# Attention maxima kept in four places instead of eight, scores issued between projections, and filler products before the experts

## The edit

`mxb` has four places for each head and query tile: one for a whole bank of four key blocks (which is reduced to one number in place of four), one for pairs of blocks (reduced as 256 keys), one for the mixed bank and one for the diagonal. The join reads 128 numbers of a partition in place of 256. In the lead-in the first chunk of scores goes ahead of the first projection and the second between the two, with VectorE's work in the same order; the number of chunks in each round stays. After the products that sort the tokens, TensorE runs 13 products of 512 columns into PSUM bank 5, whose result nothing reads; nothing waits for them.

```diff
--- before.py
+++ after.py
@@ -28,6 +28,7 @@
 NORM_EPS = 1e-4
 LORA_SCALE = 0.5
 BRANCH = 0.5
+STAY_BUSY = 13
 LOWEST = -3.0e38
 HEADS = 16
 G4 = 4
@@ -271,7 +272,7 @@
         v_all = sb("v_all", [P, NT, C], F32)
         yraw = sb("yraw", [P, NCH, CW], F32)
         rden = sb("rden", [P, NCH, DIAG, 4], F32)
-        mxb = sb("mxb", [P, 2, 4, QT, QT], F32)
+        mxb = sb("mxb", [P, 2, 4, QT, 4], F32)
         mx = sb("mx", [P, 2, 4, QT], F32)
         nm = sb("nm", [4 * QT, 3, P], F32)
         nm_parts = sb("nm_parts", [4 * QT, 3, P], BF16)
@@ -419,6 +420,11 @@
 
         PV_BANK = 4
 
+        def leading(n):
+
+            m = n - NQK // 2
+            return range(m * PAIRS // (NQK // 2), (m + 1) * PAIRS // (NQK // 2)) if m >= 0 else ()
+
         def stored(eng, n):
 
             for b in range(min(n, PARTS_RING)):
@@ -616,13 +622,12 @@
                             bv_all[:].unsqueeze(1).broadcast_to([P, G4, C]), ALU.add).then_inc(v_got, 1)
 
         def attention_dve(v, moments, normalise):
-            def qk_rest(n):
-                for w in range(2):
-                    v.wait_ge(hi_got, n * 2 + (w + 1))
-                    if n > 0:
-                        v.wait_ge(parts_done, n * 2 + (w - 1))
-                    v.scalar_tensor_tensor(out=rf[:, w, :], in0=ps[:, 2 + w, :], scalar=b_qkv[:, w:w + 1], in1=parts[:, n % PARTS_RING, w, 0, :],
-                                           op0=ALU.add, op1=ALU.subtract).then_inc(rest_got, 1)
+            def qk_rest(n, w):
+                v.wait_ge(hi_got, n * 2 + (w + 1))
+                if n > 0:
+                    v.wait_ge(parts_done, n * 2 + (w - 1))
+                v.scalar_tensor_tensor(out=rf[:, w, :], in0=ps[:, 2 + w, :], scalar=b_qkv[:, w:w + 1], in1=parts[:, n % PARTS_RING, w, 0, :],
+                                       op0=ALU.add, op1=ALU.subtract).then_inc(rest_got, 1)
 
             def join_maxima(b, q):
                 v.wait_ge(ring_free, item("pair", b, q, 2 * PAIRS - 1) + 1)
@@ -645,15 +650,15 @@
                     v.wait_ge(ring_put, item("pair", b, q, n) + 1)
                     bank, to = ps[:, ring_bank("pair", b, q, n), :], mxb[:, q % 2, h]
                     if kind < HB:
-                        ins, outs = bank.rearrange("p (j k) -> p j k", k=P), to[:, HB + kind, 0:HB]
+                        ins, outs = bank, to[:, HB + kind, 0:1]
                     elif kind < HB + NCH:
                         c = kind - HB
-                        ins, outs = bank.rearrange("p (i k) -> p i k", k=P), to[:, HB * c:HB * (c + 1), QT - 1]
+                        ins, outs = bank.rearrange("p (i k) -> p i k", k=P), to[:, HB * c:HB * (c + 1), 3]
                     elif kind == HB + NCH + 2:
-                        ins, outs = bank.rearrange("p (i k) -> p i k", k=P), to[:, 1:QT:2, QT - 2]
+                        ins, outs = bank.rearrange("p (i k) -> p i k", k=P), to[:, 1:QT:2, 2]
                     else:
                         i = MAX_BANKS[kind][0][0]
-                        ins, outs = bank.rearrange("p (i j k) -> p i j k", i=2, k=P), to[:, i:i + HB + 1:HB, HB:HB + 2]
+                        ins, outs = bank.rearrange("p (i k) -> p i k", i=2), to[:, i:i + HB + 1:HB, 1]
                     v.tensor_reduce(outs, ins, AX_X, ALU.max).then_inc(ring_free, 1)
 
             def maxima(b, q, k):
@@ -683,15 +688,19 @@
                     normalise(1, g - 1)
             v.memset(mxb[:], LOWEST).then_inc(mx_clear, 1)
             v.wait_ge(mx_clear, 1)
-            share = [k * PAIRS // (NQK // 2) for k in range(NQK // 2 + 1)]
             for n in range(NQK):
                 if n in (NCH, 2 * NCH):
                     normalise(1, n // NCH + 1)
                 take_value(v, n)
-                qk_rest(n)
-                if n >= NQK // 2:
-                    for k in range(share[n - NQK // 2], share[n - NQK // 2 + 1]):
-                        maxima(0, 0, k)
+                lead = leading(n)
+                for k in lead[0:2]:
+                    maxima(0, 0, k)
+                qk_rest(n, 0)
+                for k in lead[2:3]:
+                    maxima(0, 0, k)
+                qk_rest(n, 1)
+                for k in lead[3:]:
+                    maxima(0, 0, k)
             for k in range(EARLY):
                 maxima(0, 1, k)
 
@@ -743,11 +752,10 @@
                     mm = pe.matmul(ps[:, PV_BANK, a * C:(a + 1) * C], zT[:, t * P:(t + 1) * P], w_all[:, 2 * C:3 * C], start=True, stop=True)
                 mm.then_inc(v_mul, 1)
 
-            def project(n):
-                for w in range(2):
-                    if n > 0:
-                        pe.wait_ge(rest_got, n * 2 + (w - 1))
-                    pe.matmul(ps[:, 2 + w, :], w_all[:, w * C:(w + 1) * C], zT[:, n * CW:(n + 1) * CW], start=True, stop=True).then_inc(qk_put, 1)
+            def project(n, w):
+                if n > 0:
+                    pe.wait_ge(rest_got, n * 2 + (w - 1))
+                pe.matmul(ps[:, 2 + w, :], w_all[:, w * C:(w + 1) * C], zT[:, n * CW:(n + 1) * CW], start=True, stop=True).then_inc(qk_put, 1)
 
             def ring_wait(kind, b, q, n):
 
@@ -848,10 +855,13 @@
                         next(tr)
                 pe.wait_ge(zt_got, NG + n + 1)
                 value(n)
-                project(n)
-                if n >= NQK // 2:
-                    for k in range(share[n - NQK // 2], share[n - NQK // 2 + 1]):
+                lead = leading(n)
+                for w in range(2):
+                    for k in lead[w:w + 1]:
                         max_scores(0, 0, k)
+                    project(n, w)
+                for k in lead[2:]:
+                    max_scores(0, 0, k)
             pe.wait_ge(rest_got, 2 * NQK)
             for k in range(EARLY):
                 max_scores(0, 1, k)
@@ -1356,6 +1366,9 @@
                     mm = pe.matmul(ps[:, 4, 0:2 * NT], slot_hot[:, a, :], tile_val[:, a, :, :].rearrange("p v c -> p (v c)"),
                                    start=(a == 0), stop=(a == NT - 1))
                 mm.then_inc(tokens_put, 1)
+                for _ in range(STAY_BUSY):
+                    pe.matmul(ps[:, 5, :].rearrange("p (a k) -> p a k", k=P), ones_bf[:], ones_bf[:].unsqueeze(1).broadcast_to([P, G4, P]),
+                              start=True, stop=True)
 
             def experts(f):
                 base = f * NV
```

## The program it belongs to

```python
def ffn(x, ...):                       # 8 experts, 128 -> 512 -> 128, top 1
    xr = x @ wg_red.T
    gates = softmax(xr @ unit_rows(wg).T)
    for e in range(8):
        mask = (argmax(gates) == e)[:, None]
        h = gelu(x @ w1[e] + b1[e], approximate=False)
        out = out + mask * (h @ w2[e] + b2[e])
    return out * max(gates)[:, None]

def attn(x, ...):                      # 16 heads, head width 8
    q, k, v = split(lora_linear(x, w_attn, b_attn, la_attn, lb_attn))
    att = softmax(where(causal, q @ k.T / sqrt(8), -inf))
    return lora_linear(att @ v, w_proj, b_proj, la_proj, lb_proj)

x = x + 0.5 * ffn(layernorm(x))
x = x + attn(layernorm(x))
x = x + 0.5 * ffn(layernorm(x))
```

## Baseline

| | |
|---|---|
| time, median of 3 | 768.69 us (768.25 to 768.77) |
| the profiled execution | 767.49 us, its span 765.8 us |
| PE (TensorE) busy | 643.8 us, 84% |
| DVE (VectorE) busy | 555.0 us, 72% |
| ACT (ScalarE) busy | 464.2 us, 61% |
| POOL (GpSimd) busy | 311.9 us, 41% |

### Profiler output for the unedited kernel

How to read it: one execution, slowest core, us unless ns; L and a number is a source line. 1 busy time by engine, 2 the same in 40 slices (tenths; PEclk the granted TensorE clock), 3 DMA queues, 4 the chain that set the end, 5 groups by cost and what they waited for, 6 DMA issues and landing times.

```text
span 765.8 us, 21075 instructions
## 1 busy us (share of the span) xinstructions
PE 643.8 (84%) x7426; PEld 372.5 (49%) x7426; DVE 555.0 (72%) x1306; ACT 464.2 (61%) x862; POOL 311.9 (41%) x525
## 2 busy tenths in 40 slices
PE   2569998376649999999999999999999887479996
PEld 1259998242313443344334433343334336269996
DVE  6654443777778999999999999999999109554442
ACT  3415554372317778777877787777787774415553
POOL 5047775342212342234222432244223313057775
PEclk9859999686858999999999999999999999769999
DMA  9853311968320111012101110111010003233311
GB/s 290 217 132 104 90 54 39 227 197 289 126 87 1 52 54 39 17 51 53 44 13 51 53 52 4 51 54 51 13 43 5 5 2 111 79 98 105 86 52 40
DMA packets 61618, 59.94 MB, mean 78 GB/s; under 512 B 9242, under 2 KB 49034, under 8 KB 61517
## 3 DMA queue, kind: packets, MB, share of 16 engines
q1 hardware_dynamic: 56396, 45.74, 20.9%
q0 software_dynamic: 5120, 12.85, 5.8%
HBM read 34.74 MB, written 23.73 MB: 76 GB/s over the span
## 4 chain that ended last, share of the span: by engine, by line
PE 60%; DVE 24%; ACT 4%; issue 4%; DMA 3%; POOL 3%; POOLq 0%; SPq 0%; DVEq 0%; ACTq 0%
DVE mxb L657 15%; PE ps L827 13%; PE ps L1382 10%; PE ps L1394 9%; PE ps L784 9%; PE ps L808 6%; PE ps L778 2%; PE ps L837 2%; DVE stats L1113 2%; PE ps L750 2%; ACT arena L577 2%; POOL arena L537 1%; PE ps L1356 1%; PE ps L743 1%; PE ps L1374 1%
## 5 line engine op out<-in xcount | busy, mean ns | idle before, releaser
L657 DVE TENSOR_REDUCE mxb<-ps 128x4 f32<-128x512 f32 x576 | 357.6, 683 | 24.9 <-PE ps L784 20.4
L577 ACT ACTIVATE arena<-ps 128x1024 f32<-128x1024 f32 (+3 forms) x384 | 297.3, 815 | 89.8 <-PE ps L808 84.8
L827 PE MATMUL ps<-arena 128*32 128x256 f32 (+3 forms) x3072 | 183.5, 336 | 5.0 <-POOL arena L537 3.9
L1289 ACT ACTIVATE arena<-ps,arena 128x128 f32<-128x128 f32 x312 | 89.2, 369 | 104.5 <-PE ps L1382 104.5
L537 POOL TENSOR_SCALAR_AFFINE_SELECT arena<-arena 128x256 f32<-128x256 f32 x256 | 101.7, 407 | 119.6 <-ACT arena L577 117.0
L784 PE MATMUL ps<-arena 56*128 56x128 bf16 (+2 forms) x1280 | 116.8, 270 | 22.4 <-DVE mxb L657 18.6
L808 PE MATMUL ps<-arena 59*128 59x512 bf16 (+3 forms) x768 | 121.3, 330 | 5.9 <-ACT arena L577 3.7
L827 PEld LDWEIGHTS ps<-arena 128*32 128x32 f32 x3072 | 67.3, 108 | 83.1 <-issue 69.1
L784 PEld LDWEIGHTS ps<-arena 56*128 56x128 bf16 x1280 | 43.7, 95 | 100.6 <-DVE mxb L657 78.7
L1042 POOL DMA_INDIRECT arena<-rows_d,token x64 | 65.2, 1019 | 66.4 <-DVE token L1198 47.5
L1244 DVE SCALAR_TENSOR_TENSOR arena<-ps,arena 128x128 f32 (+1 forms) x78 | 27.4, 351 | 87.8 <-PE ps L1396 87.8
(11 more groups left out here) (153 smaller groups left out, 578.2 us busy)
## 6 DMA issues: line engine op xcount, KB each, us to landing
arena<-k_d SPq DMA_DIRECT2D x32, 224.0 KB
arena<-q_d SPq DMA_DIRECT2D x224, 32.0 KB
k_d<-arena SPq DMA_DIRECT2D x16, 384.0 KB, 3.8
rows_d<-z_sb SPq DMA_DIRECT2D x8, 544.0 KB, 5.6
q_d<-arena SPq DMA_DIRECT2D x8, 384.0 KB, 3.7
x_sb<-in_L_attn_x_dram SPq DMA_DIRECT2D x4, 512.0 KB, 5.9
w_sb<-in_L_ffn_w_dram SPq DMA_DIRECT2D x1, 2048.0 KB, 8.9
rows_d<-in_L_attn_x_dram SPq DMA_DIRECT2D x1, 2048.0 KB, 21.1
```

Source lines behind the costliest of these rows:

```text
L577: act.activation(prob[:, t % PRING, g, :, 0:n], ps[:, 2 * g:2 * g + 2, 0:n], ACT.Exp, scale=SCALE).then_inc(exp_done[g], 1)
L657: v.tensor_reduce(outs, ins, AX_X, ALU.max).then_inc(ring_free, 1)
L827: mm = pe.matmul(ps[32 * h:32 * h + 32, PV_BANK, CW - n + lo:CW - n + hi], v_aug[:, r, j, h, :], prob[:, t % PRING, h // 2, h % 2, lo:hi], ...
L1289: gelu = act.activation(hT[:, n % 2, k, :], ps[:, 2 + n % 2, k * P:(k + 1) * P], ACT.Gelu, bias=w1_now[:, n % 2, F + k:F + k + 1])
```

## Measured

The edit saved 1.3% of the run time.

| | before | after |
|---|---|---|
| time, median | 768.73 us (768.25 to 769.14) | 759.23 us (756.66 to 760.66) |
| ratio, 95% interval | | 0.9873 (0.9844 to 0.9902) |
| profiled execution, span | 767.49 us, 765.8 us | 760.66 us, 758.9 us |

The change is 9.5 us faster. The launches of the changed kernel spread over 4 us, and the profiled one is the slowest of its four, so the two traces explain 6.9 us of span.

The account below looks back on a forecast made before the run. The prediction took VectorE as the fuller engine in the lead-in (33.4 of 45.4 us busy) and TensorE as 96% busy in the quads. Terms 4 + 1.5 + 3 = 8.5 us gave 760.2 us, range 753.5 to 766.0.

Parts of the forecast that it names:

- the overlap that the forecast described: Lead-in: with scores issued between the two projections, VectorE reduces while ScalarE works; 4 of 12.0 us idle expected back.
- Order, "4 us": Lead-in, 168 to 213.4 us: the new order of scores and projections wins back 4 us, which reaches the end.
- The wait for the stacks: Lead-in, first round: stacks still loading at 170.4 us, so TensorE waits before it projects and the round gains little.
- Join, 1.5 us: Quads: join reads 128 inputs, not 256, saving 0.13 us each, 16 times 2.1 us; 1.5 us counts, TensorE nearly as full.
- Filler, 3 us: Before the experts: filler raises TensorE's clock for the first up products, 3.5 us for both layers, less 0.5 us charged.
- the 1.7 forecast: Before the experts, per layer: two groups of eight up products at 1.06 us in place of 1.91 us, 1.7 us.
- The overrun that was charged 0.5 us: Before the experts: thirteen filler products last at most 7.9 us and may pass the first tile's landing, charged 0.5 us.
- The way to slower: Lead-in scores wait 0.8 us eight times and 3 us for stacks, filler ends late: 782.6 us; slower had chance 0.05.

## Afterwards

### Why the time fell by 9.5 us, and why the prediction was right

The prediction was 760.2 us; the measured time is 759.23 us. That it came within 1 us is partly luck: measured one by one, the largest term gave more than forecast and the two others less.

**The main cause is the new order of the lead-in**, in which scores are issued ahead of and between the projections of a chunk. Put into the kernel before by itself it took 761.47 us against 768.21 us (ratio 0.9928, 0.9907 to 0.9950), 3.8 to 7.1 us of the 9.5 us. Two more kernels, one with the old order and one with the new, had products that nothing reads in TensorE's waits; over the last two chunks both ran at full clock. There the new order takes 16.16 us where the old takes 18.48 us, and VectorE is busy 92% and not 82% of them. Of these 2.3 us, 1.7 us are waits of VectorE for ScalarE's halves, which the new order doesn't have. That is the overlap that the forecast described.

**What the forecast missed is the clock.** It put the gain down to VectorE's waits for ScalarE. More than half of these were in turn waits for TensorE's projections at the lower clock: with unread products in TensorE's waits and the old order kept, they fell from 6.8 to 2.9 us in the lead-in and the kernel from 767.91 to 760.94 us (ratio 0.9902, 0.9883 to 0.9920). So keeping TensorE busy alone gives about as much as the new order alone. Kept busy and in the new order the kernel took 758.11 us. At a low clock the old order has TensorE's slow products in series with VectorE; the new one runs reductions beside them. The order is worth 2.8 us by the medians with TensorE kept busy in both and 6.7 us without. A higher clock isn't needed for its gain: the whole change, and the whole change without the filler, had lead-ins of 40.5 and 41.7 us at 0.71, where the kernel before had 44.65 us at 0.74. How much of the difference is a higher clock that the new order brings, and how much is that a low clock costs less in it, is not separated in the medians: over the launches the mean clock was 0.9278 with the new order (10 launches) and 0.9216 before (27 launches), but the filler alone had 0.9279 too, with no clear gain in time, and single traces of the new order had 0.71 as well as 0.88 in the lead-in. The Trainium skill, "TensorE: Matmul & The Clock Gate", section "What's actually happening", has the low clock as the resting state, which activity ends; the traces agree: with the unread products in its waits the old order's lead-in had 0.88 and not 0.74.

**Order, "4 us": on the low side.** The pair of traces gives 4.1 us, the medians of the order alone 6.7 us, its ratio 5.5 us, with 3.8 to 7.1 us by the interval. The wait for the stacks that the forecast named for the first round was there, 2.38 us.

**Join, 1.5 us: too large.** The join did fall by 0.134 us each, and banks did cost the same, a median of 681 ns, now that most have one or two outputs and not four. But four places alone changed nothing that could be measured (768.08 us, ratio 1.0014, 0.9993 to 1.0035). The step that failed is that, of the 2.1 us which VectorE saves, 1.5 us would count: joins still come 25.0 to 25.2 us apart, as before. From the first join to the last, the three traces with four places average 381.4 us and the five with eight 382.3 us: 0.9 us by the traces, though the lowest of the five (381.5 us) is below two of the three, and the times show none of it.

**Filler, 3 us: too large, and not shown by itself.** Alone it took 767.26 us against 768.21 us (ratio 0.9995, 0.9971 to 1.0019). The clock did rise before the experts: the first up products took 1.06 us and not 1.91 us in the second layer. From the read of the token table to the first transposes of the attention, the two traces with filler average 98.5 us and the six without 100.0 us: 1.5 us of the 1.7 forecast. In the second layer it is 89.8 against 90.6 us to the end, 0.8 us of 1.7, since the gathered tiles then set the start: the third landed late and TensorE waited 0.99 us for it. The overrun that was charged 0.5 us varied: in the second layer the filler took 4.3 us in the whole change and ended as the first tile landed, but 5.73 us by itself, where the first tile was turned 1.1 us later than before; from the second tile on nothing was left of that. Taken out of the whole change, the filler leaves 761.37 us against 759.23 us, with ratios 0.9913 (0.9885 to 0.9941) and 0.9873 (0.9844 to 0.9902) whose intervals overlap. So it is worth between nothing and some 2 us, and neither comparison is clear of noise.

**The parts don't add up to the whole.** By their ratios the order alone gives 0.72%, the filler alone 0.05% and four places alone nothing, against 1.27% for all three. Which part is worth more together with the others is open.

**The way to slower** that the forecast named, scores ahead of projections waiting 0.8 us for a bank eight times, was not met: with the order alone they waited under 0.4 us, four times, and in the whole change once. The wait for the stacks was met once, as forecast.

Left open: whether the filler alone lost in the lead-in (46.93 us at a clock of 0.69 in its one trace, against 44.65 us at 0.74 before) what it had won before it, or met that clock by chance.

### What to carry to other kernels

A wait that ends with one engine may belong to another that feeds it: look at the granted clock of the stretch before a wait is put down to the engine named. To judge a reordering in a stage with a changing clock, run old and new order with TensorE kept busy in its waits by unread products; the difference over stretches with the same clock is the order's own. Choose stretches that wait for nothing else, such as a transfer. A saving on one of two engines that wait for each other round a ring of banks, both over 94% busy (170.57 and 172.64 of 180 us), is not to be counted in full.

### What the runs showed of the hardware

- Keeping TensorE busy with products that nothing reads, only in its waits of a 45 us stage and just ahead of it, made the unchanged kernel 7.0 us faster (767.91 to 760.94 us).
- The same kernel gets different clocks from launch to launch: 27 launches of the kernel before had a mean clock of 0.916 to 0.927 and times of 765.36 to 769.98 us, with a correlation of -0.82. The Trainium skill, "TensorE: Matmul & The Clock Gate", section "What's actually happening", calls the start of the full clock "run-variable" for one kernel; the launches agree.
- Reductions of 512 numbers a partition from PSUM took a median of 681 ns both where all had four outputs and where they had one, two or four, none over 696 ns, so the outputs cost nothing visible.
